# Layer norm folded into centred projection weights, in a linear-attention and MLP kernel on one core

**Trace summary.** How to read it: one execution, slowest core, us unless ns; L and a number is a source line. 1 busy time by engine, 2 the same in 40 slices (tenths; PEclk the granted TensorE clock), 3 DMA queues, 4 the chain that set the end, 5 groups by cost and what they waited for, 6 DMA issues and landing times.

```text
span 923.2 us, 16036 instructions
## 1 busy us (share of the span) xinstructions
PE 906.9 (98%) x5358; PEld 791.4 (86%) x5358; DVE 680.0 (74%) x1699; ACT 537.6 (58%) x961; POOL 262.9 (28%) x253
## 2 busy tenths in 40 slices
PE   6999999999999999999999999999999999999997
PEld 4888988989888888988888888888988889888886
DVE  6878877879897586776857668586775867768576
ACT  4666656565547456483664747557484564836633
POOL 3235221221330314234042331414224042340421
PEclk9999999999999999999999999999999999999999
DMA  8211121121111101101011010110101011010001
GB/s 285 70 73 65 47 83 54 58 79 46 71 67 47 47 23 47 47 23 68 23 45 45 23 68 23 45 40 28 45 34 57 23 45 45 23 68 23 23 23 47
DMA packets 16158, 48.38 MB, mean 52 GB/s; under 512 B 1664, under 2 KB 5120, under 8 KB 16128
## 3 DMA queue, kind: packets, MB, share of 16 engines
q1 hardware_dynamic: 15712, 47.20, 14.3%
q10 hardware_dynamic: 416, 0.80, 0.2%
HBM read 31.21 MB, written 16.78 MB: 52 GB/s over the span
## 4 chain that ended last, share of the span: by engine, by line
PE 95%; DVE 3%; DMA 1%; ACT 0%; issue 0%; POOLq 0%; POOL 0%; ACTq 0%; DVEq 0%
PE pH L1043 35%; PE pO L1184 13%; PE pO L1223 12%; PE pH L1203 12%; PE pO L1189 7%; PE pT L1035 6%; PE pO L1082 3%; PE pO L1043 3%; PE pT L1107 2%; PE pH L1107 2%; DMA qkv_raw<-qkv_w_dram 1%; DVE kf L675 1%; DVE uT_l L962 0%; DVE fq L780 0%; PE pO L1138 0%
## 5 line engine op out<-in xcount | busy, mean ns | idle before, releaser
L255 POOL TENSOR_TENSOR rstd<-veps,half 128x4 f32<-128x4 f32 x62 | 68.3, 1102 | 586.0 <-DVE veps L248 586.0
L881 DVE TENSOR_TENSOR hT_l<-pH,hT_h 128x512 fp32r<-128x512 f32 x128 | 88.4, 691 | 72.1 <-ACT hT_h L566 72.1
L1184 PE MATMUL pO<-w_hl,hT_h 128*128 128x512 f32 x512 | 136.2, 398 | 0.0
L561 ACT ACTIVATE pH<-pH,b1c 128x512 f32<-128x512 f32 x128 | 84.8, 662 | 64.1 <-PE pH L1043 52.5
L1184 PEld LDWEIGHTS pO<-w_hl,hT_h 128*128 128x128 f32 x512 | 91.6, 188 | 16.9
L599 ACT ACTIVATE u_sb<-pH,cols 128x512 f32<-128x512 f32 x128 | 87.4, 686 | 26.9 <-PE pH L1203 23.7
L452 ACT ACTIVATE x<-r,nmr,rstd 128x256 f32<-128x256 f32 x60 | 31.2, 592 | 121.4 <-POOL nmr L257 121.4
L962 DVE TENSOR_TENSOR uT_l<-u_sb,uT_h 128x512 fp32r<-128x512 f32 x128 | 88.5, 692 | 6.0 <-ACT uT_h L603 1.7
L1043 PE MATMUL pH<-x1T_h,w_h 128*128 128x512 f32 x256 | 81.8, 400 | 0.0
L1043 PE MATMUL pH<-x1T_l,w_h 128*128 128x512 f32 x256 | 80.4, 395 | 0.0
L1043 PE MATMUL pH<-x1T_h,w_l 128*128 128x512 f32 x256 | 80.4, 395 | 0.0
(11 more groups left out here) (150 smaller groups left out, 1905.9 us busy)
## 6 DMA issues: line engine op xcount, KB each, us to landing
src_sb<-src_dram SPq DMA_DIRECT2D x16, 512.0 KB, 3.3
x_dram<-x_sb SPq DMA_DIRECT2D x16, 512.0 KB, 2.6
x_in<-x_dram SPq DMA_DIRECT2D x16, 512.0 KB, 3.2
r_sb<-src_dram SPq DMA_DIRECT2D x16, 512.0 KB, 3.3
out_dram<-o_sb SPq DMA_DIRECT2D x15, 512.0 KB, 2.7
w_raw<-w_dram SPq DMA_DIRECT2D x2, 1024.0 KB, 8.8
f_raw<-fw_dram SPq DMA_DIRECT2D x2, 1024.0 KB, 8.5
qkv_raw<-qkv_w_dram ACTq DMA_DIRECT2D x1, 768.0 KB, 6.2
```

The source lines that it names most:

```text
L255: nc.gpsimd.tensor_tensor(rstd[n][:], veps[n][:], half4[:], ALU.pow).then_inc(scale_done[n], 1)
L561: nc.scalar.activation(pH[:, m % 4], pH[:, m % 4], ACT.Gelu, bias=b1c[:, m:m + 1]).then_inc(g_done, 1)
L881: nc.vector.tensor_tensor(hT[1][:, m], pH[:, m % 4], hT[0][:, m].bitcast(F32), ALU.subtract).then_inc(hl_done, 1)
L1184: return nc.tensor.matmul(pO[:, t % 2], hT[0][:, m, t * P:(t + 1) * P], w2_hl[:, m], start=m == 0, stop=m == M - 1)
```

**Old kernel.**

| what | value |
|---|---|
| median time | 925.29 us |
| the profiled execution, time / span | 925.21 us / 923.2 us |
| PE busy in the span | 906.9 us (98%) |
| DVE, ACT, POOL busy | 680.0, 537.6, 262.9 us |
| chain that ended last | PE 95%, DVE 3%, DMA 1% |
| load of src_sb, 512 KB, issue to landing | 3.3 us |

**Task.**

```
x    = src                                      # 16 sequences x 512 tokens x 256
n1   = layer_norm(src) * g1 + be1
q,k,v = n1 @ qkv_w + qkv_b                      # 16 heads of 16
qf,kf = elu(q) + 1, elu(k) + 1
y    = (qf @ (kf^T v)) / max(qf . sum(kf), 1e-6)   # per head
x    = src + y @ out_w + out_b
a    = x + gelu(layer_norm(x)*g2+be2 @ w1 + b1) @ w2 + b2   # width 1024
r    = layer_norm(src + a)
out  = layer_norm(r + relu(r @ Wq1 + b1) @ Wq2 + b2)        # ternary weights
```

**Patch.** The layer norm of the source is no longer applied to the source. The mean is taken out by subtracting, from each column of g1*qkv_w, the mean of that column over its 256 inputs; 1/std is applied behind the product, as a per-token scale of k and v (tokens on partitions) and as a row along the free axis for q (tokens on columns). The raw source comes in already transposed, as a second input made on the host (src_t), so the transposes of xhat are gone. ScalarE takes the high part of it, GpSimd the low part; GpSimd also does the small steps from the statistics to 1/std. That row goes to DRAM and comes back broadcast to all partitions for q. VectorE scales q in PSUM (q_scale), and takes two tiles of the statistics ahead of the second half of the key features. The setup changes its order: queries of sequence 0 ahead of its keys, the shift of b1 one step later, the two loads of w2 and f2 later and into buffers used before; some small tiles are allocated behind the large ones.

```diff
+            srcT_sb = sb(ph, "srcT_sb", [P, 2, C, N])
-            w2_raw = sb(ph, "w2_raw", [P, M, D])
+            w2_raw = w1_raw[:].rearrange("p c (k d) -> p (c k) d", d=D)
...
 # SyncE
             def attention_step(i, slot, more):
                 if more:
                     sp.wait_ge(srcb_done, i + 1)
-                    sp.wait_ge(xhat_done, T * i + T)
                     sp.dma_start(src_sb[:, slot], rows_of(src_rows, i + 2)).then_inc(s_src[slot], 16)
+                    sp.wait_ge(xl_done, 2 * (i + 1))
+                    sp.dma_start(srcT_sb[:, slot], rows_of(src_cols, i + 2)).then_inc(s_srcT[slot], 16)
+                if not isinstance(i, int) or i < S - 1:
+                    load_wide(i + 1, 1 - slot)
...
+                if more:
+                    store_rstd(i + 2, slot)
...
 # GpSimd
             def attention_step(i, slot):
-                scale(pool, LN_SRC, i + 2)
+                src_low(i + 1, 1 - slot)
+                src_scale(i + 2, slot)
                 add_bias(i + 1, 1 - slot)
...
 # ScalarE
             def attention_step(i, slot):
-                norm_src(i + 1, 1 - slot)
-                kv_part(i)
+                src_high(i + 1, 1 - slot)
+                kv_part(i, slot)
                 if exists(i, 1):
                     split(i - 1, yTp, yh_done, yT)
                 q_part(i)
-                split(i + 1, xTp, xh_done, xT)
...
 # VectorE
+            def q_scale(i, slot, m):
+                if m == 0:
+                    landed(dve, s_wide, i, slot)
+                dve.wait_ge(q_mm, 2 * i + m + 1)
...
+                nc.vector.tensor_tensor(q, q, wide, ALU.mult).then_inc(qs_done, 1)
...
+                if ahead and not first:
+                    src_stats(i + 2, slot, (0, 1))
                 k_features(i, 1)
+                q_scale(i, slot, 0)
                 if exists(i, 1):
-                    split(i - 1, yh_done, yl_done, yT)
-                if ahead:
...
-                        src_stats(j, slot)
-                    moments_level(0, dve, n, j)
+                    split(i - 1, yh_done, yl_done, yT, (0,))
+                q_scale(i, slot, 1)
+                if exists(i, 1):
+                    split(i - 1, yh_done, yl_done, yT, (1,))
                 q_features(i, 0)
...
                 kv_state(i)
+                q_features(i, 1)
                 if ahead:
-                    moments_level(3, dve, n, j)
-                    split(i + 1, xh_done, xl_done, xT)
+                    src_stats(i + 2, slot, (0, 1, 2, 3) if first else (2, 3))
...
 # TensorE
-                else:
-                    pe.wait_ge(xhat_done, T * (i + 1) + T)
-                    transposes(xhat, xTp)
...
-            attention_step(0, before_state=lambda: shift_w1(0))
+            attention_step(0, 0)
             pe.wait_ge(wsplit, 2 * C + 2)
-            attention_step(1, before_state=lambda: shift_w1(1))
-            attention_step(2, before_state=lambda: pe.wait_ge(b1c_done, 1))
+            attention_step(1, 1, before_state=lambda: shift_w1(0))
+            attention_step(2, 0, before_state=lambda: shift_w1(1))
+            attention_step(3, 1, before_state=lambda: pe.wait_ge(b1c_done, 1))
```

More of the change, by code:

```diff
@@ L52, in exists, with build @@
     return not isinstance(i, int) or i >= back
-def build(nc, src, qkv_w, out_w, w1, w2, fw1, fw2, cols_in, rows_in, const_in, out):
+def build(nc, src, src_t, qkv_w, out_w, w1, w2, fw1, fw2, cols_in, rows_in, const_in, out):
     src_rows = src.rearrange("s (p t) d -> (s p) (t d)", t=T)
     out_rows = out.rearrange("s (p t) d -> (s p) (t d)", t=T)
+    src_cols = src_t.rearrange("s p c n -> (s p) (c n)")
+    rstd_dram = nc.dram_tensor("rstd_dram", (S, N), F32, kind="Internal").ap()
     x_dram = nc.dram_tensor("x_dram", (S * P, T * D), F32, kind="Internal").ap()
@@ L128, in build @@
             srcb = sb(ph, "srcb", [P, 2, T, D])
-            xhat = sb(ph, "xhat", [P, T, D])
-            xT = [sb(ph, f"xT_{k}", [P, C, N], F32R) for k in "hl"]
+            srcT_sb = sb(ph, "srcT_sb", [P, 2, C, N])
+            xT = [sb(ph, f"xT_{k}", [P, 2, C, N], F32R) for k in "hl"]
+            rstd_src = sb(ph, "rstd_src", [P, 2, T])
+            rstd_wide = sb(ph, "rstd_wide", [P, 2, N])
+            inv_d = sb(ph, "inv_d", [P, T])
+            eps4 = sb(ph, "eps4", [P, T])
+            src_dif = sb(ph, "src_dif", [P, T])
+            src_sqr = sb(ph, "src_sqr", [P, T])
+            src_m2 = sb(ph, "src_m2", [P, T])
+            src_var = sb(ph, "src_var", [P, T])
             k1 = sb(ph, "k1", [P, T, D])
@@ L164, in build @@
             last_x2 = r_sb
+            last_bn = sb(ph, "last_bn", [P, T, 6])
+            last_mv = sb(ph, "last_mv", [P, T, 2])
+            last_veps = sb(ph, "last_veps", [P, T])
+            last_rstd = sb(ph, "last_rstd", [P, T])
+            x2_mv = sb(ph, "x2_mv", [P, T, 2])
+            x2_veps = sb(ph, "x2_veps", [P, T])
+            x2_rstd = sb(ph, "x2_rstd", [P, T])
         pT = whole.enter_context(nc.psum_tensor("pT", [P, C, N], F32))
@@ L213, in build @@
         HEAD = 6
+        WARM = 12
         def last_bank(t):
@@ L295, in _ @@
                 attention_step(i, i % 2, True)
+                if i == 2:
+                    sp.wait_ge(w1_scaled, C)
+                    sp.wait_ge(b1_mm, 2)
+                    sp.dma_start(w2_raw, w2.rearrange("(m p) n -> p m n", p=P)).then_inc(s_w2, 16)
+                if i == 3:
+                    sp.wait_ge(w_lo, 1)
+                    sp.dma_start(f2_raw, fw2.rearrange("(m p) n -> p m n", p=P)).then_inc(s_f2, 16)
             with sp.Fori(FIRST, LAST, 2) as i:
@@ L361, in low_part, with src_low, src_scale @@
                 nc.gpsimd.tensor_tensor(parts[1], raw, parts[0].bitcast(F32), ALU.subtract).then_inc(w_lo, 1)
+            def src_low(j, slot):
+                for c in range(C):
+                    pool.wait_ge(xh_done, 2 * j + c + 1)
+                    nc.gpsimd.tensor_tensor(xT[1][:, slot, c], srcT_sb[:, slot, c], xT[0][:, slot, c].bitcast(F32),
+                                            ALU.subtract).then_inc(xl_done, 1)
+            def src_scale(j, slot):
+                b = bn[LN_SRC]
+                pool.wait_ge(stats_done[LN_SRC], T * j + T)
+                nc.gpsimd.tensor_tensor(src_dif[:], b[:, :, 1], b[:, :, 4], ALU.subtract).then_inc(src_level, 1)
+                nc.gpsimd.tensor_tensor(src_m2[:], b[:, :, 2], b[:, :, 5], ALU.add).then_inc(src_level, 1)
+                pool.wait_ge(src_level, 7 * j + 1)
+                nc.gpsimd.tensor_tensor(src_dif[:], src_dif[:], half4[:], ALU.mult).then_inc(src_level, 1)
+                pool.wait_ge(src_level, 7 * j + 2)
+                nc.gpsimd.tensor_tensor(src_m2[:], src_m2[:], inv_d[:], ALU.mult).then_inc(src_level, 1)
+                pool.wait_ge(src_level, 7 * j + 3)
+                nc.gpsimd.tensor_tensor(src_sqr[:], src_dif[:], src_dif[:], ALU.mult).then_inc(src_level, 1)
+                pool.wait_ge(src_level, 7 * j + 5)
+                nc.gpsimd.tensor_tensor(src_var[:], src_m2[:], src_sqr[:], ALU.add).then_inc(src_level, 1)
+                pool.wait_ge(src_level, 7 * j + 6)
+                nc.gpsimd.tensor_tensor(src_var[:], src_var[:], eps4[:], ALU.add).then_inc(src_level, 1)
+                pool.wait_ge(src_level, 7 * j + 7)
+                if exists(j, 2):
+                    pool.wait_ge(k1_done, T * (j - 1))
+                    pool.wait_ge(qs_done, 2 * (j - 1))
+                    pool.wait_ge(s_rstd, 16 * (j - 1))
+                nc.gpsimd.tensor_tensor(rstd_src[:, slot], src_var[:], half4[:], ALU.pow).then_inc(src_rstd_done, 1)
@@ L453, in normalise, with src_high, v_tile @@
                                          scale=rstd[n][:, t:t + 1]).then_inc(norm_done[n], 1)
[L455 to L461, removed]
+            def src_high(j, slot):
+                landed(act, s_srcT, j, slot)
+                if exists(j, 2):
+                    act.wait_ge(q_mm, 2 * (j - 1))
+                for c in range(C):
+                    nc.scalar.activation(xT[0][:, slot, c], srcT_sb[:, slot, c], ACT.Copy).then_inc(xh_done, 1)
+            def v_tile(i, slot, t):
                 act.wait_ge(kv_mm, T * i + t + 1)
@@ L472, in k_exp, with kv_part @@
                                      bias=minus1[:]).then_inc(ek_done, 1)
-            def kv_part(i):
+            def kv_part(i, slot):
+                act.wait_ge(src_rstd_done, i + 1)
                 if exists(i, 1):
                     act.wait_ge(s_mm, i)
-                v_tile(i, 0)
-                v_tile(i, 1)
+                v_tile(i, slot, 0)
+                v_tile(i, slot, 1)
                 k_exp(i, 0)
-                v_tile(i, 2)
-                v_tile(i, 3)
+                v_tile(i, slot, 2)
+                v_tile(i, slot, 3)
                 k_exp(i, 1)
@@ L513, in _ @@
             nc.scalar.activation(warm[:], minus1[:], ACT.Exp)
[L514 to L524, removed]
+            src_high(0, 0)
```

(138 more changed lines are left out.)

143 lines of the change are left out of this document (80 added, 63 removed).

**Outcome.** Slower: a run takes 0.98% more time than it did.

The changed kernel takes 934.46 us (median of 4 runs, 933.93 to 934.75) against 925.35 us of the kernel before: ratio 1.0098, 95% interval [1.0081, 1.0116]. It is 1% slower, where 917.3 us was forecast. The profiled execution took 934.26 us, with a span of 932.5 us.

What follows compares the result with a forecast made beforehand. TensorE was taken to bound the attention stage (busy 50.00 of 50 us). 925.3 - 13.0 (transposes) + 2.5 (ring stalls) + 1.5 (ternary weights) + 1 (start) = 917.3 us, between 911.5 and 923.5.

Steps and rivals of the forecast that it cites:

- The gain from TensorE's order: Attention stage: eight transposes of xhat, 0.87 us a step, leave TensorE 15 times, saving 13.0 us.
- Its sum stays under the step: Attention stage: VectorE's work, about 13.1 us a step, stays below the step, 16.64 us before and 15.77 forecast.
- The ring through the load of the source: Attention steps: circular wait of statistics, 1/std, bias additions and load, about 15.9 us; 0.2 us stall in some 12 steps, 2.5 us.
- The ternary steps: Last four attention steps: VectorE also makes the ternary weights, with less room than before; 1.5 us lost.
- The start: Kernel start: queries some 4 us earlier, but 1/std goes through DRAM and half of b1's shift moves; 1 us lost.
- The MLP stage stays as it is: MLP stage, after attention: no change in its time, so no term in the sum.
- The other side that the prediction named: Attention: circular wait takes 17 us, slower small GpSimd steps and colliding loads, every step longer, about 930 us; chance of slower 0.09.

**Why the prediction was wrong.**

The forecast was 917.3 us with a range up to 923.5 and 0.84 for faster; the kernel took 934.46 us against 925.35 before. A step below is the time from one sequence's first copy of v to the next one's; the ordinary steps are those from sequence 7 to sequence 12, with no work on weights in them.

**The gain from TensorE's order (13.0 us): the mechanism was right, its size was not reached.** The forecast was that the eight transposes of a step, 0.87 us, leave TensorE's order. They did, and TensorE worked 9.7 us less in the whole span. In the old kernel with only seven small tiles moved, ordinary steps took 16.52 us on average. With VectorE freed of the two obstacles below, the new one takes 15.96, 0.56 less and not 0.87. Some 0.24 us of the rest goes to the output product, which now begins at the moment the low part of y arrives: its first 12 matmuls take 1.67 us, its second 12 take 1.42. In the changed kernel as it is, with the obstacles, the ordinary step took 16.35 us.

**"Its sum stays under the step": the step of the prediction that failed.** VectorE's load was summed from its busy time in the kernel before, 13.1 us a step, and VectorE was held harmless because that is less than the step. The sum did stay under it (41.97 us busy in 50, or 13.7 in a step of 16.35). But TensorE's state product waits for the key features, not for the sum, and the durations behind the sum are not fixed while wide subtractions run on GpSimd. A key-feature instruction of 0.68 us took 1.13 to 1.33 us in ordinary steps and 3.13 us in the worst, ending 0.55 us after a GpSimd subtraction had ended; a comparison of 0.47 us and a ternary result of 0.75 us took 1.20 and 1.66. The trace of the kernel before had the sign of it: two of its key features took 2.18 and 2.89 us while GpSimd made the low parts of w1 and w2. With only the low part of the source taken off GpSimd, the changed kernel took 929.1 us.

**The ring through the load of the source: right mechanism, far too small a size (2.5 us).** The ring runs from VectorE's last statistics through 1/std and the bias additions on GpSimd to the load of the source, and back to VectorE's next statistics. It was estimated at 15.9 us with the median load of 3.3 us. Where a load of 1 MB had been issued 2.4 us ahead, the load took 6.5 to 7.1 us, so VectorE stood still for 2.00, 1.66 and 3.56 us in three early steps; in ordinary steps with the source's low part off GpSimd the ring takes about 16.5 us. With the two early statistics alone moved behind the q features, so that the key features no longer wait for that load, the kernel took 930.8 us.

**The main cause of the measured outcome is these two together.** The key features, which TensorE's state product waits for, stand behind a load on one side and behind GpSimd's wide instructions on the other. Removing one gave 3.6 or 5.4 us, removing both 14.3 us (934.5 to 920.1), and leaving out GpSimd's two weight subtractions as well brought 914.7: 19.7 us in all, more than the 9.1 us by which the change made the kernel slower. But the last 5.4 us are in part a cost of the old kernel too, and the old kernel with seven small tiles moved took 917.3 us, so 2.5 us is all that the change gained over it even then. Part of the loss is the clock: TensorE stood still for 2.6 and 2.2 us, and about the end of each wait the granted clock was at the level of 1.2 GHz for 3.4 us (from 100.8 and 121.2 us), 1.7 us of work each; with both obstacles removed these two windows are gone, and only two in the first 35 us are left.

**The ternary steps (1.5 us) were mis-sized for the same reason.** The last three steps between copies of v, in which VectorE also makes the ternary weights, took 18.68, 18.30 and 19.11 us against 16.35 of the ordinary ones, 7.0 us in sum; with the source's low part off GpSimd they took 16.92, 16.92 and 17.75.

**The start (1 us) was mis-sized.** The second sequence's first copy of v begins at 34.60 us, 2.3 us later than before, although half of the shift of b1 (1.7 us) had left that stretch: 4.0 us. No run took this apart, so its cause stays open. The trace shows a new chain there (the scaling of q, then relu, exp and the q features, for which TensorE waits 4.1 us), and a stretch at 1.2 GHz from 29.1 us that covers the numerators.

**"The MLP stage stays as it is" was wrong, in the change's favour.** It got 6.9 us shorter with the same instructions. Moving the seven small tiles alone, in the old kernel, took it from 925.2 to 917.3 us. Against that kernel the changed one is 17.2 us slower, and not 9.1. By my estimate, 934.5 + 6.9, it would have taken about 941 us with the MLP stage of before: that the forecast missed by 17 us and not by 24 is luck.

The other side that the prediction named, a ring of 17 us in every step and 930 us, had the right place and the wrong shape: the ordinary steps stayed under the old 16.64 us, and the time was lost at the start and in six steps, three with large loads or weight subtractions and three with the ternary weights.

**What to carry to other kernels.**

Work moved from VectorE to GpSimd is not free for VectorE: look at what VectorE runs at that moment, and keep wide GpSimd instructions away from its instructions with two operands in SBUF, above all in front of a product that TensorE waits for. Look for it in the trace before the change, one instruction at a time: here a group's median of 0.68 us hid two of 2.2 and 2.9. A wait that is just met on the median is not met where a large load is in flight; don't put statistics for later in front of features that are needed now. When two obstacles stand side by side, each test alone shows little, so test them together; and when only small tiles move, compare the pace of the same matmuls before and after.

**What was not expected of the hardware.**

- The place of a tile in SBUF changes the pace of fp32r matmuls of 512 columns: 233 ns against 228 ns for the w1 product, 233 against 227 ns for the ternary one (7.47 and 7.25 us for 32), worth 8.0 us of 925 here. A pad of 32 bytes gave 6.4 us.
- A comparison with one tensor operand (128x512, fp32, 0.47 us) is blocked by GpSimd as well, up to 1.61 us; key tiles and bn_stats of the same stretch were not (0.47 to 0.48 and 0.41 us). "SBUF — State Buffer" of the Trainium skill, section "Who interferes with whom", counts tensor_scalar among the instructions that can enter a mode with two ports and contend in it, which agrees with 0.47 us for 512 elements, where an instruction with two inputs takes 0.68.
- Blocking works both ways: two GpSimd subtractions in a row (the source's low part, 128x512 each) took 2.50 us in ordinary steps and 2.95 us when a key feature ran between them.
- Scaling q in place in PSUM took 1.06 us where the 1/std row was read with a step of four elements, and 0.69 us where the row was read straight and the PSUM side walked in steps.
